# Two layers of attention and feed-forward: late weights of layer 0 split in other turns, and a held-back bias addition

## The diff under test

w_o is split in turn 4 of batch 0, w_base in turn 12 of batch 0 and w_lb in turn 4 of batch 1, by ScalarE and GpSimd alike. The load of the third batch's transposed input (xT_in[:, 2]) is issued ahead of that of w_lb instead of behind it. In the second feed-forward GpSimd waits, before it adds the bias to chunks 1 to 3, until the last chunk is normalised (normed reaches CT, 4 tiles).

```diff
@@ layer0, sync
+            sp.wait_ge(xs_lo, 2)
+            sp.dma_start(xT32[:], xT_in[:, 2]).then_inc(xt_in, 16)
             sp.wait_ge(w_lo, KT + 2)
             sp.dma_start(raw[:, 0, 0:D], w_lb).then_inc(raw_in, 16)
...
-            sp.wait_ge(xs_lo, 2)
-            sp.dma_start(xT32[:], xT_in[:, 2]).then_inc(xt_in, 16)
             sp.wait_ge(w_lo, KT + 3)
@@ layer0, scalar, batch
-                    if i == 6:
-                        if first:
-                            split_late(0)
-                    if i == 9:
-                        if first:
-                            split_late(1)
...
-                    if i == 12:
-                        if first:
-                            split_late(2)
+                    if i == 4 and first:
+                        split_late(0)
+                    if i == 12 and first:
+                        split_late(1)
+                    if i == 4 and second:
+                        split_late(2)
@@ layer0, gpsimd, batch
-                    if i == 7:
-                        if first:
-                            split_late(0)
-                            split_late(1)
+                    if i == 4 and first:
+                        split_late(0)
...
+                    if i == 12:
+                        if heads:
+                            split_next(n)
                         if first:
-                            split_late(2)
-                    if i == 12:
-                        if heads:
-                            split_next(n)
+                            split_late(1)
+                    if i == 4 and second:
+                        split_late(2)
@@ ffn1, gpsimd
             rescale(0)
+            pool.wait_ge(normed, CT)
             add_b2(1)
             add_b2(2)
             add_b2(3)
```

More of the change, by code:

```diff
@@ L666, in batch @@
             def batch(b, heads, tails):
-                m, n, first = b - 1, b + 1, isinstance(b, int) and b == 0
+                m, n, first, second = b - 1, b + 1, isinstance(b, int) and b == 0, isinstance(b, int) and b == 1
                 for i in range(NP):
@@ L1131, in batch @@
                             split_next(n)
+                        if first:
+                            split_late(1)
+                    if i == 4 and second:
+                        split_late(2)
                     if i == 14:
```

## What the kernel has to compute

```python
x = L0_attn_x                                                     # (8, 256, 512)
x = _layernorm(x + _L0_attn_ref(x, Wq, Wk, Wv, Wo))               # 32 heads of 16, 8 key heads
x = _layernorm(x + _L0_ffn_ref(x, W_base, b_base, W_router, b_router, lora_A, lora_B))
x = _layernorm(x + _L1_attn_ref(x, wq, wk, wv, wo))               # 32 heads of 128, 8 key heads
x = _layernorm(x + _L1_ffn_ref(x, W1, fc1_bias, W2, fc2_bias))    # gelu(x @ W1 + b1) @ W2 + b2
```

## The kernel as it stood

| What | us |
|---|---|
| median of 3 runs (2256.89 to 2257.73) | 2257.12 |
| the profiled execution, its own time | 2256.7 |
| its span in the trace | 2254.9 |
| TensorE busy (95% of the span) | 2152.6 |
| VectorE busy (67%) | 1516.2 |
| ScalarE busy (49%) | 1094.7 |
| GpSimd busy (35%) | 791.8 |

### Profiler output for the unedited kernel

How to read it: one execution, slowest core, us unless ns; L and a number is a source line. 1 busy time by engine, 2 the same in 40 slices (tenths; PEclk the granted TensorE clock), 3 DMA queues, 4 the chain that set the end, 5 groups by cost and what they waited for, 6 DMA issues and landing times. The chain is left out here.

```text
span 2254.9 us, 45032 instructions
## 1 busy us (share of the span) xinstructions
PE 2152.6 (95%) x14656; PEld 1890.3 (84%) x14656; DVE 1516.2 (67%) x4834; ACT 1094.7 (49%) x2782; POOL 791.8 (35%) x620
## 2 busy tenths in 40 slices
PE   5799999987799999999999999999999998999998
PEld 4577777765799999999999999999999996888886
DVE  5466666664578777777777778777777896333336
ACT  4877787873344444444445434445344443222222
POOL 2444443422334433434434434335334334101011
PEclk7899999998899999999999999999999999999999
DMA  2110011121700100000000000000000000000001
GB/s 89 57 41 18 37 47 47 37 75 38 294 0 0 48 0 19 28 0 19 28 0 19 28 0 19 28 0 22 24 0 19 0 0 29 19 28 28 19 19 74
DMA packets 19832, 73.05 MB, mean 32 GB/s; under 512 B 2624, under 2 KB 3136, under 8 KB 17600
## 3 DMA queue, kind: packets, MB, share of 16 engines
q1 hardware_dynamic: 19776, 72.36, 9.0%
HBM read 55.57 MB, written 16.78 MB: 32 GB/s over the span
## 5 line engine op out<-in xcount | busy, mean ns | idle before, releaser
L1440 ACT ACTIVATE a_q_hi<-kept_rows 128x512 fp32r<-128x512 f32 x128 | 81.2, 634 | 403.0 <-POOL kept_rows L1242 400.9
L1427 ACT ACTIVATE kept_rows<-kept_rows,a_nmax 128x128 f32<-128x128 f32 (+1 forms) x512 | 226.9, 445 | 66.1 <-DVE a_nmax L1514 64.7
L26 PE MATMUL a_bank<-a_XT_hi,a_Wq_lo 128*128 (+1 forms) x896 | 253.6, 283 | 0.0
L24 PE MATMUL a_bank<-a_XT_hi,a_Wq_hi 128*128 (+1 forms) x896 | 253.6, 283 | 0.0
L25 PE MATMUL a_bank<-a_XT_lo,a_Wq_hi 128*128 (+1 forms) x896 | 253.6, 283 | 0.0
L825 DVE CUSTOM_DVE_ANT_0 l_p<-l_bank,kept_mask 128x256 f32<-128x256 f32 (+1 forms) x512 | 152.0, 353 | 141.0 <-issue 86.6
L1242 POOL TENSOR_TENSOR kept_rows<-kept_rows,a_tmp 128x512 f32<-128x512 f32 x127 | 164.3, 1294 | 191.5 <-DVE a_tmp L1534 191.5
L24 PE MATMUL a_bank<-a_Wo_hi,a_o_hi 128*128 128x512 f32 x512 | 205.5, 401 | 1.1 <-DVE a_o_lo L1492 1.1
L1640 POOL TENSOR_TENSOR a_k<-a_k,a_tmp 128x256 f32<-128x256 f32 x64 | 47.1, 737 | 453.4 <-DVE a_tmp L1534 453.4
L26 PE MATMUL a_bank<-a_Wo_hi,a_o_lo 128*128 128x512 f32 x512 | 199.8, 390 | 0.0
L25 PE MATMUL a_bank<-a_Wo_lo,a_o_hi 128*128 128x512 f32 x512 | 199.4, 390 | 0.0
(11 more groups left out here) (268 smaller groups left out, 6589.9 us busy)
## 6 DMA issues: line engine op xcount, KB each, us to landing
kept_stage<-w_attn SPq DMA_DIRECT2D x7, 1536.0 KB, 6.1
kept_stage<-w_attn SPq DMA_DIRECT2D x8, 1024.0 KB, 4.9
kept_raw<-w_ffn SPq DMA_DIRECT2D x8, 513.0 KB, 3.5
kept_rows<-xT SPq DMA_DIRECT2D x8, 512.0 KB, 5.5
l_X<-x SPq DMA_DIRECT2D x8, 512.0 KB, 3.9
x<-l_X SPq DMA_DIRECT2D x16, 256.0 KB, 2.0
x2T_hi<-kept_stage SPq DMA_DIRECT2D x8, 512.0 KB, 4.3
x2T_lo<-kept_stage SPq DMA_DIRECT2D x8, 512.0 KB, 5.1
```

Source lines behind the costliest of these rows:

```text
L24: pe.matmul(out, w[0], x[0], start=first, stop=False)
L26: return pe.matmul(out, w[1], x[0], start=False, stop=last)
L1427: act.activation(t, t, ACT.Exp, bias=nmax[:, j:j + 1], scale=-1.0, accum_out=rsum[:, j:j + 1]).then_inc(exp_done, 1)
```

## Forecast, written ahead of the run

TensorE was taken to bound the whole kernel, with ScalarE setting the pace in batch 0. The sum was 2257.1 - 6 (batch 0) - 4.5 (feed-forward) = 2246.6 us, range 2242 to 2252.

## Timing with the edit

Change in run time: -0.51%.

The kernel after takes 2246.26 us (median of 6 runs, 2245.2 to 2247.45), against 2257.52 us (6 runs) of the kernel before: a ratio of 0.9949, 95% interval 0.9937 to 0.9962. That is 11.3 us less. The predicted 2246.6 us is met, but the two parts of the sum are not: the feed-forward gave more than forecast and batch 0 less.

The account below looks back on a forecast made before the run.

Parts of the forecast that it names:

- the two parts of the sum: Batch 0 gains about 6 us and the last feed-forward about 4.5 us, taken off 2257.1 us.
- Feed-forward, forecast 4.5 us: Last feed-forward: normalising without GpSimd's bias additions beside it shortens TensorE's wait and slow clock; gain about 4.5 us.
- both terms: Feed-forward: normalisation 3.8 us shorter ahead of TensorE's 5.89 us wait; another 1 us back from the slow clock.
- a danger: Feed-forward: postponed additions slow VectorE's next work as much; with batch 0's gain eaten too, 2257 us (within 0.2%: 0.06).
- the bias would still be in time: Feed-forward: with the additions postponed, the bias still arrives before it is used.
- Batch 0, forecast 6 us: Batch 0: ScalarE's transfer waits go, w_o's earlier split costs some, a faster clock returns some; gain about 6 us.
- the first two terms: Batch 0: ScalarE's waits of 2.93 and 1.88 us go (4.8 us); w_o's split in turn 4 gives back about 1.5 us.
- the clock's term: Late in batch 0, clock granted at only 0.69: fewer stalls bring some 2.5 us back, an estimate.
- Batch 1, forecast nothing: Batch 1: the small split falls into idle time of GpSimd and costs nothing.

Follow-up runs that it names:

- Layer 0's edits alone: The kernel after without the held-back bias additions, keeping only the turns of the late splits and the order of the loads: 2254.26 us, ratio 0.9982.

## Looking back

### Why the prediction was right, and where its parts were not

**The main cause.** About two thirds of the 11.3 us come from one line in the last feed-forward: GpSimd waits with most of the bias additions until VectorE has normalised the last chunk of tokens. That line alone took the kernel before from 2258.4 to 2250.8 us. While GpSimd adds (two inputs from SBUF), VectorE's normalisation of four tiles takes 5.80 us, without it 1.92 us. Four spare additions put beside it in the kernel after brought the 5.80 us back and took the time from 2246.3 to 2254.9 us. So the company of the two engines is shown to be the cause; what they share inside the chip, no run here measures.

The Trainium skill's "SBUF — State Buffer", section "Who interferes with whom", has a rule for it: VectorE and GpSimd share a port pair, and when VectorE works in one of its two-port modes, which tensor_scalar (the normalisation's instruction) can enter, the engine that issues first holds the pair for its whole instruction while the other blocks. The trace agrees in who is held up: 1.45 us a tile (5.80 / 4) beside additions of 1.40 us each (5.58 / 4, the spare ones), 0.48 us a tile (1.92 / 4) alone. How far the one blocks the other it does not settle: an addition of 1.26 us and a tile of 0.48 us in strict turns would make 1.74 us. The page also says that a VectorE operation with at most one SBUF input, outside those modes, is left alone. The trace agrees: the accumulations, whose other input is in PSUM, take 2.47 us for four with and without GpSimd's work beside them.

**Feed-forward, forecast 4.5 us, measured 7.6 us.** The forecast was that the normalisation gets 3.8 us shorter, that TensorE's stall of 5.89 us behind it shrinks by as much, and that 1 us comes back from the slow clock after the stall (which makes 4.8, put down as 4.5). The mechanism was right and both terms too small. The normalisation did get 3.88 us shorter. But the forecast left out the subtraction behind it, which reads two SBUF operands and had been held up too: 3.43 us before, 1.29 us after, another 2.14 us. So the chain got 6.02 us shorter, and TensorE's whole stall vanished instead of most of it. With it went the half clock (granted 0.50) that followed. From the step on which the normalisation waits to the second group's weights, the kernel before took 28.41 us, of which TensorE was busy for 22.52 and stood for 5.89; the kernel after took 20.82 us, all busy. That is 5.89 us of stall and 1.70 us of slower matmuls, against 3.8 and 1 forecast.

That the postponed additions might slow VectorE's next work as much was named as a danger. They do slow a later subtraction, to 2.77 us for two tiles where 1.29 us is its time without them, but TensorE does not wait behind that one. That the bias would still be in time was right: no VectorE wait on it shows in the trace.

**Batch 0, forecast 6 us, measured about 4 us.** The forecast was that two waits of ScalarE for transfers go (2.93 and 1.88 us, together 4.8), that w_o's split (1.91 us of ScalarE) in turn 4 instead of turn 6 costs 1.5 us, and that a faster clock gives back 2.5 us. Layer 0's edits alone took the kernel from 2258.4 to 2254.3 us, and batch 0 got 3.80 us shorter in the trace. Both waits for transfers went. TensorE stands for 2.90 us less, near the 3.3 us that the first two terms make. What failed is the clock's term: TensorE's busy time, for the same number of matmuls, fell by 0.90 us (1.59 us in another execution of the same layer 0), not by 2.5. The mean granted clock rose only from 0.89 to 0.91 (0.94 in that other execution).

The reason is the place of w_o's split, which the forecast priced as a wait alone. With that split alone back in turn 6 the kernel took 2242.6 us, and batch 0 was 3.06 us shorter than in the kernel after: 1.06 us less standing and 2.00 us less busy time, at a clock of 0.97. So the move cost about 3 us (2.5 us against the other execution) where 1.5 had been set down, the larger part of it as slower matmuls (2.00 and 1.31 us). With w_o in turn 6 the clock's term comes to 2.90 us. TensorE runs no projections around the split in turn 4, so its wait there grew from 0.76 to 2.56 us, and ScalarE waits 2.27 us for TensorE a little later, while TensorE does the projections. GpSimd's half of the split ran directly behind the same instruction in either place, so ScalarE's half makes the difference.

The move of w_o was not needed either: with it undone, ScalarE still waits for no transfer in batch 0. That leaves the later splits of w_base and w_lb and the new order of the loads. Their shares are not parted. The later split of w_base needs the new order: in the old one the third input, which is split in turn 11, would come behind the load of w_lb, and that load waits for the split of w_base, now in turn 12. The new order alone was not run.

**Batch 1, forecast nothing.** Right: the batch takes 61.94 us by GpSimd's marks, 61.97 us before. GpSimd's small split of 1.29 us ends there 2.62 us before its next input arrives.

That the total of 2246.6 us was met to 0.3 us is luck: the two errors, about 3 us too little and 2 us too much, nearly cancelled. Not settled is why the clock shortly after the feed-forward began differs between executions with the same instructions: the part ahead of the normalisation took 23.5 us in four profiles and 25.1 us in two, at a granted clock of 1.00 and 0.93.

### What to carry to other kernels

When two operations on VectorE and GpSimd overlap and both read SBUF, compare each one's duration beside the other with its duration alone, and follow the delayed engine through all that it does next: the neighbour behind the obvious victim may be held up as well. Work that must be done somewhere in a pipelined loop belongs where the engine that it would starve has other work queued. Count a stall on TensorE together with the slow stretch behind it: here w_o's place cost 1.06 us as standing and 2.00 us as slower matmuls. When a change has several parts, ask of each whether the others need it.

### What the runs showed of the hardware

Four GpSimd additions, with nothing depending on their results, took the kernel from 2246.3 to 2254.9 us. The mutual slowing is lopsided: an addition of 128x512 on GpSimd took 1.26 us (5.03 / 4) while VectorE read an input from PSUM or stood, and 1.40 us (5.58 / 4) beside the normalisation, while VectorE's 0.48 us a tile became 1.45 us. TensorE's half clock, 1.2 GHz, is seen after stalls of 5.89 and 4.80 us (granted 0.50 and 0.59 in the stretch that follows). It is seen after a stall of 2.56 us in batch 0 too: there the 128x128 transposes take 0.42 us instead of 0.27 us, and the 10 us around it were granted 0.83.
